# Attention stage: TensorE code rolled into loops, scatter sends split around the rotation, closing loads issued earlier

**Profiler page.** One profiled execution on the slowest core, in us unless ns is written; L12 is line 12 of the kernel. 1 busy time (PEld: TensorE's weight loads), 2 busy tenths in 40 slices (PEclk: granted clock), 3 DMA queues, 4 the chain that ended last, 5 costly groups with the idle time before them and its releaser, 6 DMA issues. The chain is left out here.

```text
span 2502.6 us, 57008 instructions
## 1 busy us (share of the span) xinstructions
PE 2293.1 (92%) x20696; PEld 1644.2 (66%) x20697; DVE 1391.0 (56%) x3950; ACT 932.5 (37%) x2197; POOL 899.5 (36%) x659
## 2 busy tenths in 40 slices
PE   7999999999987688788899999998899999799995
PEld 5555556655565456556577666776899999666664
DVE  6675332222236856566677787776333333377685
ACT  3211111111125335344455655554222222264562
POOL 3002001554446445545534443442111111256761
PEclk9999999999998889999999999998999999999998
DMA  6013103975447233433332333333676776355441
GB/s 216 17 51 118 48 19 110 277 213 163 118 107 239 71 100 101 128 89 109 103 81 73 93 102 88 99 82 113 242 245 235 239 242 235 98 145 161 146 113 59
DMA packets 158631, 330.84 MB, mean 132 GB/s; under 512 B 25056, under 2 KB 95216, under 8 KB 148048
## 3 DMA queue, kind: packets, MB, share of 16 engines
q1 hardware_dynamic: 137472, 284.98, 36.7%
q0 software_dynamic: 20944, 42.94, 6.6%
HBM read 193.61 MB, written 67.12 MB: 104 GB/s over the span
## 5 line engine op out<-in xcount | busy, mean ns | idle before, releaser
L1675 ACT ACTIVATE at_p<-at_p,at_nmax 128x640 f32<-128x640 f32 (+7 forms) x512 | 393.2, 771 | 214.9 <-DVE at_nmax L1901 214.6
L1901 DVE CUSTOM_DVE_ANT_0 at_p<-at_ps,atk_mask 128x512 f32<-128x512 f32 (+3 forms) x512 | 281.1, 581 | 190.2 <-PE at_ps L1608 142.4
L1919 DVE STREAM_TRANSPOSE at_pB<-at_p 128x512 f32<-128x512 f32 (+3 forms) x512 | 279.4, 586 | 122.4 <-PE at_ps L1629 109.6
L1608 PE MATMUL at_ps<-kept_big 64*128 64x512 f32 (+3 forms) x1536 | 289.9, 510 | 36.9 <-POOL kept_big L1731 12.2
L1725 POOL TENSOR_TENSOR kept_big<-kept_xg,atk_cos 128x1024 f32<-128x1024 f32 x64 | 151.4, 2366 | 403.7 <-ACT kept_xg L1700 403.7
L1593 PE MATMUL at_ps<-atk_h,atk_w 128*128 128x512 f32 x512 | 241.0, 615 | 12.5 <-SPq L1389 12.5
L1629 PE MATMUL at_ps<-at_pB,at_v_blocks 32*64 32x256 f32 (+1 forms) x8192 | 209.2, 344 | 22.3 <-issue 15.9
L1608 PEld LDWEIGHTS at_ps<-kept_big 64*128 64x128 f32 x1536 | 133.5, 190 | 141.0 <-issue 45.1
L1629 PEld LDWEIGHTS at_ps<-at_pB,at_v_blocks 32*64 32x64 f32 x8192 | 183.6, 133 | 59.0 <-DVE at_nmax L1901 27.1
L1938 DVE SCALAR_TENSOR_TENSOR kept_big<-at_ps,at_inv,kept_big 128x256 f32<-128x256 f32 x512 | 203.7, 475 | 31.7 <-PE at_ps L1650 31.6
L1065 PE MATMUL ex_ps<-kept_big 128*128 128x512 f32 x480 | 210.2, 596 | 0.9 <-ACT kept_big L1122 0.9
(11 more groups left out here) (249 smaller groups left out, 3651.4 us busy)
## 6 DMA issues: line engine op xcount, KB each, us to landing
moe_w<-in_w_w SPq DMA_DIRECT2D x53, 1028.0 KB
kept_xg<-kept_xg SPq DMA_DIRECT2D x256, 128.0 KB, 2.3
at_v_blocks<-atk_first_w SPq DMA_DIRECT2D x512, 64.0 KB, 2.0
atk_first_w<-in_w_w SPq DMA_DIRECT2D x18, 1028.0 KB, 4.4
atk_w<-in_w_qkv SPq DMA_DIRECT2D x32, 384.0 KB, 3.2
slot_in<-kept_big SPq DMA_DIRECT2D x9, 1032.0 KB
kept_big<-in_w_eg SPq DMA_DIRECT2D x16, 512.0 KB
kept_big<-in_w_eu SPq DMA_DIRECT2D x16, 512.0 KB
```

The source lines that it names most:

```text
L1608: pe.matmul(banks[e][:, 0:to - at], qkT[x][e * DH:(e + 1) * DH, n * P:(n + 1) * P], qkT[x][e * DH:(e + 1) * DH, T + at:T + to], start=True ...
L1675: act.activation(buf, buf, ACT.Exp, bias=nmax[:, unit:unit + 1], scale=-1.0, accum_out=rsum[:, unit:unit + 1]).then_inc(exp_done, 1)
L1901: ins = dve.tensor_tensor_reduce(out=p[unit % LAG][:, at:to], in0=ring[BANK_OF["S", (t, c), e]][:, 0:to - at], in1=mask[:, 0:CH] if to <= ...
L1919: dve.transpose(strided(pB[e][:, t * P:(t + 1) * P], TURN_STEP, keys), tiles(p[unit % LAG][:, 0:keys * P], keys)).then_inc(turned, 1)
```

**Starting point.**

| | before |
|---|---|
| median of 3 runs | 2504.4 us (2503.97 to 2506.97) |
| profiled execution | 2504.4 us, span 2502.6 us |
| TensorE matmul busy | 2293.1 us (92%), 20696 matmuls |
| VectorE busy | 1391.0 us (56%) |
| ScalarE busy | 932.5 us (37%) |
| GpSimd busy | 899.5 us (36%) |
| granted TensorE clock, mean | 0.962 |

**Reference program.**

```python
# attention of the second layer: 16 heads of 64, causal
q, k, v = map(to_heads, (q, k, v))
q, k = apply_rope(pos, q) * SCALE, apply_rope(pos, k)
sim = jnp.where(causal_mask, neg, jnp.einsum('bhid,bhjd->bhij', q, k))
out = jnp.einsum('bhij,bhjd->bhid', jax.nn.softmax(sim, axis=-1), v)
return out.transpose(0, 2, 1, 3).reshape(b, n, INNER) @ Wo
# experts of the second layer: 8 experts, the best 2 of each token
_, idx_BSK = jax.lax.top_k(scores_BSN + biases_N[None, None, :], K)
y_NMD = jnp.einsum('nmh,nhd->nmd', jax.nn.silu(a_NMH) * b_NMH, Wl2) + bl2[:, None, :]
```

**Change tried.** Three edits, all in the attention. TensorE's program uses the helper `run`, which wraps two pairs in a loop with register counters, instead of a written-out program: over both blocks its back edge is taken 8 times between pairs (2, 3 and 2 in "at", 1 in "at2"). GpSimd's eight indirect sends of a pair are split: the first four (with the row load, the two copies and the waits ahead of them) come between the two halves of the rotation, the last four after the second half. In "at2", SyncE issues the loads of group `pr` at the start of pair `pr`, right after the projection weights, instead of inside pair `pr - 1` ahead of the copies of v; the store of group `pr - 1` is issued after the pair's copies of v.

```diff
-                def pair(it, u, load_w, load_wo, half_free=lambda half: None, ready=lambda: None):
+                def pair(it, u, load_w, load_wo, half_free=lambda half: None, then=lambda: None, ready=lambda: None):
 
                     sp.wait_ge(w_ps, it * 4 + ONE)
                     sp.dma_start(wo[1 - u][:, :], load_wo).then_inc(wo_in[1 - u], 16)
+                    then()
                     for half in range(2):
                         swap(it + 1, half)
                         half_free(half)
@@
                     sp.wait_ge(d.y_kept, 16 + ONE)
-                    close_load(0)
                     for pr in range(PAIRS - 1):
                         load_w = d.w["qkv"][(pr + 3) * P:(pr + 4) * P, :] if pr + 3 < PAIRS else None
-
-                        def next_group():
-                            close_store(pr - 1)
-                            close_load(pr + 1)
-
-                        pair(pr, pr % 2, load_w, wo_of(pr + 1), ready=next_group)
+                        pair(pr, pr % 2, load_w, wo_of(pr + 1), then=lambda: close_load(pr))
+                        close_store(pr - 1)
+                    sp.wait_ge(w_ps, (PAIRS - 1) * 4 + ONE)
+                    close_load(PAIRS - 1)
@@
-                pairs = nb * PAIRS
-                act_on("first", -1, -1, 1, -1)
-                for it in range(pairs):
-                    act_on("both" if it < pairs - 1 else "last", it, it % PAIRS, it % 2, it // PAIRS)
+                run(pe, act_on)
@@
+                def send(of, ns):
+                    for n in ns:
+                        at = of // B * NT + of % B * TB + n
+                        pool.indirect_dma_start(out=d.xd, out_offset=bass.IndirectOffsetOnAxis(ap=d.tok_slot[:, at:at + 1], axis=0),
+                                                in_=rows[of % 2][:, n * ROW:(n + 1) * ROW], in_offset=None).then_inc(sent, 16)
@@
                         rotate(of, 0)
-                        rotate(of, 1)
-                        if of > 0 and of % PAIRS == 0:
-                            end(of // PAIRS - 1)
+                        if of == TOP * B + 1:
+                            for stage in ("moe", "at2"):
+                                d.signals[stage].count(pool)
                         j = of - 1
@@
                             pool.wait_ge(rows_in[j % 2], 16 * (j // 2 + 1))
-                            for n in range(TB):
-                                pool.indirect_dma_start(out=d.xd, out_offset=bass.IndirectOffsetOnAxis(ap=d.tok_slot[:, at + n:at + n + 1], axis=0),
-                                                        in_=rows[j % 2][:, n * ROW:(n + 1) * ROW], in_offset=None).then_inc(sent, 16)
-                        elif j == TOP * B:
-                            for stage in ("moe", "at2"):
-                                d.signals[stage].count(pool)
+                            send(j, range(0, TB // 2))
+                        rotate(of, 1)
+                        if of > 0 and of % PAIRS == 0:
+                            end(of // PAIRS - 1)
+                        if 0 <= j < TOP * B:
+                            send(j, range(TB // 2, TB))
```

**Outcome.** Slower: a run takes 1.3% more time than it did.

The changed kernel is slower: 2537.2 us median (2534.2 to 2540.2, 4 runs) against 2505.1 us before (2503.97 to 2506.97, 4 runs, one more than in the table above), a ratio of 1.0128 with the 95% interval [1.011, 1.0145], so 32 us more. Its profiled execution has a span of 2540.1 us at a mean granted clock of 0.957.

A forecast was written before the change was run, and what follows sets the result against it. The prediction took TensorE to bound the attention, slowed during GpSimd's sends by a late instruction stream. It summed 2504.4 - 35 (sends) - 8 (closing loads) + 8 (loops) = 2469 us, range 2425 to 2512.

The forecast's parts named there:

- the one on the closing loads: Last block: closing loads issued at the pair's start meet long matmuls instead of V; swapped copies queue behind, rotation has slack: -8 us.
- The sends: Attention pairs with GpSimd's sends: sends cost some 70 us over eight pairs; splitting them takes half back, -35 us.
- The reason given: During the eight sends instructions come late: ScalarE sits up to 5.83 us before a ready eviction, TensorE 9.00 us behind it.
- The loops: TensorE's attention program: the loop takes its back edge 8 times, in all +8 us.
- The foretold price of 1 us a back edge: TensorE's loop: a jump cost 5.1 us where the expert block begins; about 1 us allowed, part should be hidden.
- The other way that the prediction named: Attention: starved instruction stream costs the same wherever sends lie, back edges 5.1 us each, 41 us in all: 2545 us; slower 0.16.

**Why the prediction was wrong.**

It foretold 2469 us, a gain of 35 us, and the kernel lost 32 us.

**The main cause.** In the last block the change put 2 MB of closing loads (four transfers of 512 KB, fewer for the last groups) ahead of the swapped copies that GpSimd's rotation of the next pair's q and k needs. The copies were issued later and arrived later, the rotation ended after TensorE had run out of other work, and TensorE waited for it up to 7.0 us a pair, then worked at a lower clock. The last block grew from 257.7 us to 296.7 us (first to last projection of its eight pairs). With only the closing loads and stores put back where they were, it took 250.4 us and the kernel 2494.7 us against 2505.4 us before; so this part of the change cost 1.9%, 48 us.

**The step that failed** was the one on the closing loads: minus 8 us for moving them away from the product with v, with the remark that the swapped copies would queue behind them but the rotation had a few us of slack. The mechanism was named and not priced. In a pair of the kernel before, the slack was 4.5 us (rotation done at 2394.96 us, needed at 2399.49 us). In the changed kernel the delay of the same pair was 11 us: the copies were issued 5 us later against the start of the pair's output projection, and their data came 10.2 us after the issue instead of 4.2 us, 6 us more. The gain of 8 us was not reached either: with the loops and the split sends in both kernels, moving the loads from beside the product with v to behind the first half's copies took the seven pairs from 250.4 us to 246.7 us, 4 us, in one trace of each. The parts of the loss:

- 2 MB of loads take some 8 us to land (a load of 512 KB landed 4.5, 5.9 or 8.1 us after its issue, by its place in the group, in the kernel before). Cutting only their bytes to a quarter, with the store out of the way, took the sum of the seven pairs from 282.7 us to 247.4 us, 35 us. Putting them behind the first half's copies gave 246.7 us at full size, and 2480.6 us for the kernel. The Trainium skill says, in "DMA: Bandwidth & Descriptors", section "Queues, rings and completion order", that each DMA engine takes the descriptors of one ring in ring order. By that, copies that SyncE issues behind its loads wait for them; the traces agree, with 9.7 us from the first issue to the first half's use behind the loads and 4.2 us ahead of them.
- The store of a group had moved to the end of the pair, and the next loads wait until the store ahead has landed (3.3 us at the median, 4.3 us in the kernel before). SyncE sat in that wait ahead of the copies, 12.7 us in six times, at most 2.3 us. With the store alone put back into the pair the sum of the seven pairs fell from 296.7 us to 282.7 us, 14 us, and the kernel to 2522.5 us.
- The clock paid in addition: behind the wait of 6.97 us twelve score matmuls took 2.93 us instead of 1.57 us, at a granted clock of 0.71 over the next 12 us. That is a mean between the levels of 1.2 and 2.4 GHz; the engine had idled 6.97 us before.

**The sends** (four of GpSimd's eight indirect sends of a pair moved between the halves of the rotation), foretold at minus 35 us, were right in direction and in about the size: split alone they gave minus 26 us (2481.6 us against 2505.4 us, ratio 0.9897 [0.9836, 0.9957]), and minus 17 us beside the loops (0.9937 with both against 1.0007 with the loops alone). The reason given, that instructions come late during a burst of eight sends, fits ScalarE's waits ahead of the copy of the V result, which the profile lays to no work on the core: 66.4 us before and 16.1 us with the bursts halved. That the sends delay the instructions was not isolated by a run of its own and is not shown.

**The loops** (TensorE's program wrapped two pairs at a time), foretold at plus 8 us, cost between minus 5 and plus 9 us alone (ratio 1.0007 [0.9979, 1.0034]). The foretold price of 1 us a back edge was too low: at each of the eight back edges TensorE idled about 2.4 us in the changed kernel (19.5 us in 8 times) and worked at a lower clock behind it. These are the waits that the profile lays to VectorE's projection sums, although the weight load before them shows "issue", as in the timeline of the changed kernel (start, us, instruction, idle before it) at one back edge:

```profile
1333.47 0.44 PEld L1591 LDWEIGHTS at_ps<-atk_h,atk_w 128*128 128x128 f32 x2 [3.00 <-issue]
1333.47 5.39 PE L1591 MATMUL at_ps<-atk_h,atk_w 128*128 128x512 f32 x8 [2.60 <-DVE kept_big L1939]
```

Eight matmuls take 5.39 us here and 3.70 us in a pair without a back edge. What the sum missed is that the loops give something back: in the last block, with the loops alone, the gaps on "issue" in the products with v fell from 12.4 us to 5.8 us, and the block from 257.7 us to 248.8 us. Why it does was not settled. The Trainium skill says, in "Runtime: NRT & Kernel Launch", section "Instruction fetch mechanics", that code is fetched ahead in sequence in blocks of 16 KB and that a taken branch out of the fetched pages stalls. By that each back edge, which jumps back over 936 matmuls and their weight loads, must cost a fetch. The traces agree, with the gap of 3.00 us at the back edge and the instruction packets of the queue q8: 141 (2.31 MB) in the two kernels without the loops, 156 (2.56 MB) in all six with them, about 16 KB for each packet more. The other way that the prediction named, all back edges at 5.1 us and no gain from the sends, came near the measured time with its 2545 us, by luck: the back edges cost less, the sends gained, and the closing loads, for which it had no loss, cost 48 us.

**The sum**, by the runs: sends minus 26 us, closing loads plus 48 us, and the loops about plus 10 us beside the sends (0.9937 against 0.9897, their intervals overlap), together plus 32 us. Taken in the other order it is plus 2 us for the loops and minus 17 us for the sends beside them; which of the two splits is nearer the truth the runs don't tell.

**What to carry to other kernels.**

When bulk loads are moved to another slot of a queue, list what is issued behind them in that slot, and compare the landing time of the bulk with the slack of each of these: here loads that take some 8 us met a copy with 4.5 us of slack, once in nearly every pair. Small transfers that a compute chain waits for go first; the same full loads right behind the first of them cost nothing that shows and left the kernel at 0.9904 of the time before. And where a queue's issuer waits for a store to land before it may load, the place of the store is part of the change: put back alone, it was worth 14 us here while the loads lay ahead of the copies.

**What the runs showed of the hardware that was not expected.**

- Rolling TensorE's 468-matmul pairs into a two-pair loop cost about 2.4 us of idle time at every back edge and a spell of low clock behind it, 9 to 11 us in all over the 15 pairs without sends in "at"; the last block took 9 us less with the loops alone.
- A burst of eight indirect sends by GpSimd coincided with waits of ScalarE of up to 9.8 us that the profile lays to no work on the core; in two bursts of four, the sum of these waits fell by three quarters.
- A wait of 7 us cost TensorE more than 7 us: the granted clock over the next 12 us was 0.71, and the score matmuls right behind the wait took 1.9 times as long.
